# Three buffers of stacked rows, copies spread over three batches, and a rearranged opening with key rotations on VectorE

**Profiler page.** The page is one execution under the profiler, slowest core; times in us unless marked ns, Lnnn a source line. Parts: engine busy times, 40 slices in busy tenths (PEclk is TensorE's granted clock), DMA queues, the critical chain, the costliest instruction groups (busy, mean ns, idle before and its releaser), DMA issues.

```text
span 477.3 us, 13288 instructions
## 1 busy us (share of the span) xinstructions
PE 410.1 (86%) x3805; PEld 276.2 (58%) x3806; DVE 305.7 (64%) x1161; ACT 261.7 (55%) x582; POOL 248.1 (52%) x205
## 2 busy tenths in 40 slices
PE   6576989897989899898988785999599999999991
PEld 2233546464654656555565454777477777787871
DVE  6467688787888888777787542555565555555550
ACT  3231758686876867766665533564245554555540
POOL 4455024226454555445434356557866546886663
PEclk9756999899999989899787585999899999999997
DMA  6350414228287521504201322344444433444320
GB/s 183 81 117 20 124 47 119 62 67 233 65 235 221 155 67 45 156 20 134 66 25 45 82 66 45 44 75 68 96 57 57 59 47 51 61 61 55 36 28 0
DMA packets 57422, 39.07 MB, mean 82 GB/s; under 512 B 8819, under 2 KB 55158, under 8 KB 57366
## 3 DMA queue, kind: packets, MB, share of 16 engines
q1 hardware_dynamic: 43190, 28.47, 22.6%
q0 software_dynamic: 12736, 8.64, 12.9%
q10 hardware_dynamic: 1440, 1.25, 1.1%
HBM read 14.26 MB, written 11.75 MB: 54 GB/s over the span
## 4 chain that ended last, share of the span: by engine, by line
PE 64%; DVE 12%; issue 8%; ACT 7%; another core or an unknown queue 3%; SPq 2%; DMA 1%; ACTq 1%; POOLq 0%; POOL 0%; DVEq 0%
PE bank L1562 11%; PE bank L1540 9%; PE bank L1542 9%; PE bank L1331 5%; PE bank L1552 5%; PE bank L1358 3%; DVE nmx L815 3%; PE bank L1305 3%; PE bank L1363 2%; PE bank L1318 2%; ACT pt L570 2%; PE bank L1273 2%; SPq L248 2%; PE bank L1532 2%
## 5 line engine op out<-in xcount | busy, mean ns | idle before, releaser
L506 POOL DMA_INDIRECT out<-ys,yi x72 | 112.6, 1564 | 58.3 <-issue 31.1
L422 POOL DMA_INDIRECT slots_dram<-xr,slu x64 | 63.4, 991 | 64.7 <-ACT pt L570 50.5
L815 DVE TENSOR_REDUCE nmx<-bank 128x4 f32<-128x512 f32 x128 | 82.0, 682 | 7.7 <-PE bank L1305 7.0
L570 ACT ACTIVATE pt<-bank 128x512 f32<-128x512 f32 x128 | 72.4, 594 | 18.6 <-PE bank L1318 15.2
L1562 PEld LDWEIGHTS bank<-wf_sb,hT 128*128 128x128 f32 (+1 forms) x432 | 58.4, 196 | 35.4 <-issue 31.4
L1562 PE MATMUL bank<-wf_sb,hT 128*128 (+1 forms) x432 | 63.4, 284 | 16.3 <-DVE hT L1173 10.5
L1163 DVE TENSOR_TENSOR hh<-sg,bank 128x352 f32<-128x352 f32 x72 | 37.5, 521 | 52.0 <-ACT sg L706 24.7
L714 ACT ACTIVATE ys<-bank,yc 128x128 f32<-128x128 f32 x72 | 26.5, 368 | 71.8 <-PE bank L1562 35.0
L1540 PE MATMUL bank<-wf_sb,xT 128*128 x144 | 57.3, 481 | 0.2
L1331 PE MATMUL bank<-pt,v 128*9 128x128 f32 x1024 | 52.8, 291 | 3.7 <-ACT pt L570 2.6
L1542 PE MATMUL bank<-wf_sb,xT 128*128 x144 | 55.6, 468 | 0.0
(11 more groups left out here) (186 smaller groups left out, 719.5 us busy)
## 6 DMA issues: line engine op xcount, KB each, us to landing
qs<-parts SPq DMA_DIRECT2D x48, 128.0 KB
ks<-parts SPq DMA_DIRECT2D x42, 128.0 KB
xs<-slots_dram SPq DMA_DIRECT2D x72, 66.0 KB
wf_sb<-in_wup SPq DMA_DIRECT2D x8, 352.0 KB
x_sb<-in_x SPq DMA_DIRECT2D x8, 256.0 KB, 3.6
ctx_sb<-in_ctx_in SPq DMA_DIRECT2D x8, 256.0 KB
out<-x_sb SPq DMA_DIRECT2D x8, 256.0 KB, 2.4
out<-ys,yi POOLq DMA_INDIRECT x72
```

The lines of the kernel that those rows point to most:

```text
L422: nc.gpsimd.indirect_dma_start(out=slots_dram, out_offset=bass.IndirectOffsetOnAxis(ap=slu[:, c % 2, k, kk:kk + 1], axis=0), in_=xr[:, c % ...
L506: nc.gpsimd.indirect_dma_start(out=out.rearrange("b s d -> (b s) d"), out_offset=bass.IndirectOffsetOnAxis(ap=yi[:, r:r + 1], axis=0), in_ ...
L570: nc.scalar.activation(pt[:, 4 * g:4 * g + 4, :], STB[g % 2][:, :].rearrange("p (h s) -> p h s", h=4), ACT.Exp, scale=SCORE_SCALE).then_in ...
L815: nc.vector.tensor_reduce(nmx[:, b % 2, at:at + 4], SB[g % 2][:, :].rearrange("p (h s) -> p h s", h=4), AX.X, ALU.max, negate=True).then_i ...
```

**Starting point.**

- time, median of 3 runs: 477.48 us (476.99 to 480.26)
- profiled execution: its own time, its span: 479.14 us, 477.3 us
- TensorE (PE) busy: 410.1 us (86%)
- VectorE (DVE) busy: 305.7 us (64%)
- ScalarE (ACT) busy: 261.7 us (55%)
- GpSimd (POOL) busy: 248.1 us (52%)
- granted TensorE clock, mean: 0.905 of full

**Reference program.**

```python
q = _apply_rope(q); k = _apply_rope(k)          # x * cos + rotate_half(x) * sin
Q = split_heads(q @ Wq_w.T + Wq_b)
K = split_heads(k @ Wk_w.T + Wk_b)
V = split_heads(v @ Wv_w.T + Wv_b)
scores = einsum('bhqd,bhkd->bhqk', Q, K) / sqrt(8)
attn = softmax(scores, axis=-1)
out = einsum('bhqk,bhkd->bhqd', attn, V) ... @ Wo_w.T + Wo_b
...
x = x + tanh(g_xattn[0]) * xattn(layernorm(x), ctx_1024, ctx_1024, ...)
x = x + tanh(g_ffn[0]) * ffn(layernorm(x), norm_scale, w_router, w_up, w_down)   # top 2 of 8 experts, SiLU gate
```

**Modification.**

`qs` and `ks` get a third buffer. The twelve copies of chunk c + 1 were all issued in the batch u = 0 of chunk c; now the three of the queries' high part go out one batch earlier (u = 3 of the chunk before), the other queries' copies and the keys' high part at u = 0, and the keys' middle and low parts at u = 1. In the opening VectorE takes over the key rotations of chunks 0 and 1 and the low parts of chunk 0 from GpSimd; the normalisation of chunk 1, the projection of values, the bias sums and several waits are reordered; the dummy matmuls that stood as one block of 12 behind the scores of two batches are spread over other places.

```diff
--- before.py
+++ after.py
@@ -31,6 +31,7 @@
 COMBO_K = (0, 1, 2, 0, 1, 0)
 SLOT = 8
 NMAX = 2
+NST = 3
 ROWS = DK * SLOT - NMAX
 STACKED = 16 * 2 * len(COMBO_Q)
 HC = -(-H // 128)
@@ -44,7 +45,7 @@
 NT += -NT % R
 RW = 132
 NCA = 3 * 128
-WARM1, WARM2 = 24, 12
+WARM1, WARM2, WARM3, WARM4 = 24, 2, 16, 4
 NA = 5
 TA = (2 * NA * CT - E * 127) // 128 // R * R
 TILE0, TILES = (0, TA), (TA, NT - TA)
@@ -120,8 +121,8 @@
         qa, qb, ka, kb = (sb(n, [128, CT]) for n in ("qa", "qb", "ka", "kb"))
         r1 = sb("r1", [128, 2, CT])
         parts = sb("parts", [128, 2, 3, CT], BF16)
-        qs = sb("qs", [128, 2, NI, CT], BF16)
-        ks = sb("ks", [128, 2, NI, CT], BF16)
+        qs = sb("qs", [128, NST, NI, CT], BF16)
+        ks = sb("ks", [128, NST, NI, CT], BF16)
         v9 = sb("v9", [128, 2, CH, NH, DK + 1])
         nmx = sb("nmx", [128, 2, NH])
         mTs = sb("mTs", [NH, 2, NMAX, S], BF16)
@@ -245,12 +246,12 @@
             def stack(n, t, combos):
 
                 for m in combos:
-                    sp.dma_start((qs, ks)[t][m:128:SLOT, n % 2, :, :], parts[:, t, (COMBO_Q, COMBO_K)[t][m], :])\
+                    sp.dma_start((qs, ks)[t][m:128:SLOT, n % NST, :, :], parts[:, t, (COMBO_Q, COMBO_K)[t][m], :])\
                         .then_inc(stack_in[n % 2], 16)
 
             def stack_free(n):
-                if n >= 2:
-                    sp.wait_ge(pe_st, 16 * (n - 1))
+                if n >= NST:
+                    sp.wait_ge(pe_st, 16 * (n - NST + 1))
 
             def stack_q_high(n):
                 sp.wait_ge(a_hq, n + 1)
@@ -278,7 +279,7 @@
                 t0 = (b % CH) * S
                 for part in range(NMAX):
                     row = ROWS + part
-                    sp.dma_start(qs[row:128:64, b // CH % 2, :, t0:t0 + S], mTs[:, b % 2, part, :])\
+                    sp.dma_start(qs[row:128:64, b // CH % NST, :, t0:t0 + S], mTs[:, b % 2, part, :])\
                         .then_inc(m_in[b % 2], 16)
 
             def store(c):
@@ -296,15 +297,18 @@
                              (wr_sb[:, :], wr)):
                 sp.dma_start(dst, src).then_inc(w2_in, 16)
             load_x(2)
+            load_ctx(2)
+            load_x(3)
             sp.wait_ge(d_zero, 1)
             stack_q_high(0)
             stack_q_low(0)
-            load_ctx(2)
-            load_x(3)
+            sp.wait_ge(zeroed, 2)
+            stack_k_high(0)
+            maxima(0)
+            sp.wait_ge(zeroed, 8)
+            stack_q_high(1)
+            maxima(1)
             load_ctx(3)
-            maxima(0)
-            sp.wait_ge(zeroed, 6)
-            maxima(1)
 
             wf = wf_sb[:, :].rearrange("p (e w) -> p e w", e=E)
 
@@ -319,22 +323,23 @@
 
             for b in range(B):
                 c, u = b // CH, b % CH
+                if u == 3 and there(c + 2):
+                    stack_free(c + 2)
+                    stack_q_high(c + 2)
                 if u == 0 and there(c + 1):
-                    stack_free(c + 1)
-                    stack_q_high(c + 1)
+                    stack_q_low(c + 1)
+                    stack_k_high(c + 1)
+                if u == 1 and there(c + 1):
+                    stack_k_low(c + 1)
+                if real(b + 2):
+                    maxima(b + 2)
                 if u == 1 and there(c - 2):
                     store(c - 2)
                 if u == 2 and there(c + 4):
                     load_x(c + 4)
                     load_ctx(c + 4)
-                if u == 0 and there(c + 1):
-                    stack_q_low(c + 1)
-                    stack_k_high(c + 1)
-                    stack_k_low(c + 1)
                 if 8 <= b < 8 + E:
                     ffn_weights(b - 8)
-                if real(b + 2):
-                    maxima(b + 2)
 
             def pads():
 
@@ -434,25 +439,23 @@
                 for kk in range(2):
                     scatter(c, k, kk)
 
-            pool.dma_start(tok_sb[:, :, :], tokrow).then_inc(scattered[1], 16)
             nc.gpsimd.memset(mhalf[:, :, :], -0.5).then_inc(zeroed, 1)
+            nc.gpsimd.memset(ks[:, 0, :, :].bitcast(U32), 0x3F803F80).then_inc(zeroed, 1)
+            nc.gpsimd.memset(qs[:, 1, :, :].bitcast(U32), 0).then_inc(zeroed, 1)
             pool.wait_ge(zeroed, 1)
-            nc.gpsimd.memset(ks[:, 0, :, :].bitcast(U32), 0x3F803F80).then_inc(zeroed, 1)
-            pool.wait_ge(zeroed, 2)
             power(0)
             nc.gpsimd.memset(pad_sb[:, :], 0.0).then_inc(zeroed, 1)
-            pool.wait_ge(zeroed, 3)
+            pool.wait_ge(zeroed, 4)
             nc.gpsimd.memset(pad_sb[:, D:D + 1].bitcast(U32), PAD_ROW).then_inc(zeroed, 1)
-            pool.wait_ge(zeroed, 4)
+            pool.wait_ge(d_rs, 1)
+            nc.gpsimd.memset(ks[:, 1, :, :].bitcast(U32), 0x3F803F80).then_inc(zeroed, 1)
+            pool.wait_ge(zeroed, 6)
+            power(1)
             pool.wait_ge(c_in, 16 * NW0)
-            rotate_k(0)
-            power(1)
-            low(0, 0)
-            low(0, 1)
-            rotate_k(1)
             power(2)
-            nc.gpsimd.memset(qs[:, 1, :, :].bitcast(U32), 0).then_inc(zeroed, 1)
-            nc.gpsimd.memset(ks[:, 1, :, :].bitcast(U32), 0x3F803F80).then_inc(zeroed, 1)
+            nc.gpsimd.memset(qs[:, 2, :, :].bitcast(U32), 0).then_inc(zeroed, 1)
+            nc.gpsimd.memset(ks[:, 2, :, :].bitcast(U32), 0x3F803F80).then_inc(zeroed, 1)
+            pool.dma_start(tok_sb[:, :, :], tokrow).then_inc(scattered[1], 16)
             pool.dma_start(slots_dram[TRASH:TRASH + 128, :], pad_sb[:, :]).then_inc(scattered[0], 16)
             for r in range(R):
                 pool.dma_start(slots_dram[TRASH + 128 + r:TRASH + 129 + r, :], pad_sb[0:1, :]).then_inc(sent[r], 16)
@@ -610,7 +613,7 @@
                 act.wait_ge(d_top, c + 1)
                 nc.scalar.activation(ee[:, :, :], sub[:, :, :], ACT.Exp).then_inc(a_e, 1)
 
-            def stack_k_first(combos):
+            def stack_k_rest(combos):
 
                 for m in combos:
                     act.dma_start(ks[m:128:SLOT, 0, :, :], parts[:, 1, COMBO_K[m], :]).then_inc(stack_in[0], 16)
@@ -625,22 +628,20 @@
             transposed_x(0, HB)
             transposed_ctx(0, PR)
             act.wait_ge(c_in, 16 * NW0)
+            normalise(1)
             high(0, 0, STB[0])
+            act.wait_ge(w2_in, 16 * NW2)
+            values(0, SMALL)
+            middle(0, 0)
             high(0, 1, STB[1])
-            middle(0, 0)
+            transposed_x(1, HB)
+            transposed_ctx(1, PR)
             middle(0, 1)
             act.wait_ge(zeroed, 2)
-            act.wait_ge(a_hk, 1)
-            stack_k_first((0, 3, 5))
             act.wait_ge(a_mk, 1)
-            stack_k_first((1, 4))
-            normalise(1)
+            stack_k_rest((1, 4))
             act.wait_ge(p_lk, 1)
-            stack_k_first((2,))
-            act.wait_ge(w2_in, 16 * NW2)
-            values(0, SMALL)
-            transposed_x(1, HB)
-            transposed_ctx(1, PR)
+            stack_k_rest((2,))
             high(1, 0, HB)
             high(1, 1, PR)
             middle(1, 0)
@@ -753,17 +754,25 @@
 
         @block.vector
         def _(dve):
-            def bias_parts():
-
-                ch = Chain(dve, d_bo, 0)
-                ch.link(nc.vector.tensor_tensor(bop[:, 0, :], SMALL[0:3, 0:D], bo_sb[:, :], ALU.add))
-                ch.link(nc.vector.tensor_copy(bhigh[:, 0, :], bop[:, 0, :]))
-                ch.link(nc.vector.tensor_tensor(bop[:, 1, :], bop[:, 0, :], bhigh[:, 0, :], ALU.subtract))
-                ch.link(nc.vector.tensor_copy(bhigh[:, 1, :], bop[:, 1, :]))
-                ch.link(nc.vector.tensor_tensor(bhigh[:, 2, :], bop[:, 1, :], bhigh[:, 1, :], ALU.subtract))
-                ch.link(nc.vector.tensor_scalar(bop[:, 0, :], bhigh[:, 0, :], ident[0:3, 0:1], None, ALU.mult))
-                ch.link(nc.vector.scalar_tensor_tensor(bop[:, 1, :], bhigh[:, 1, :], ident[0:3, 1:2], bop[:, 0, :],
-                                                       ALU.mult, ALU.add))
+            bias = Chain(dve, d_bo, 0)
+
+            def bias_high():
+
+                dve.wait_ge(pe_bo, 1)
+                bias.link(nc.vector.tensor_tensor(bop[:, 0, :], SB[1][0:3, 0:D], bo_sb[:, :], ALU.add))
+                bias.link(nc.vector.tensor_copy(bhigh[:, 0, :], bop[:, 0, :]))
+                bias.link(nc.vector.tensor_tensor(bop[:, 1, :], bop[:, 0, :], bhigh[:, 0, :], ALU.subtract))
+
+            def bias_low():
+
+                bias.link(nc.vector.tensor_copy(bhigh[:, 1, :], bop[:, 1, :]))
+                bias.link(nc.vector.tensor_tensor(bhigh[:, 2, :], bop[:, 1, :], bhigh[:, 1, :], ALU.subtract))
+
+            def bias_rows():
+
+                bias.link(nc.vector.tensor_scalar(bop[:, 0, :], bhigh[:, 0, :], ident[0:3, 0:1], None, ALU.mult))
+                bias.link(nc.vector.scalar_tensor_tensor(bop[:, 1, :], bhigh[:, 1, :], ident[0:3, 1:2], bop[:, 0, :],
```

(69 more changed lines are left out.)

**After the run.** Change in run time: -2.5%.

The changed kernel takes 464.23 us (median of 10 runs, 461.74 to 468.28) against 478.09 us before (10 runs, 472.65 to 482.04): a ratio of 0.9746 with a 95% interval of 0.9699 to 0.9793, some 12 us by the ratio. Medians here are over all executions, while ratios leave out those over 1.5% above the fastest of their kernel, so the two can differ by some tenths of a per cent.

What follows compares the result with a forecast made beforehand. Beyond the serial opening the kernel was taken as paced by TensorE (410.1 of 477.3 us busy), so an earlier start should reach the end. Sum: 477.5 - 10 + 1 = 468.5 us, range 463.5 to 474 us.

Steps and rivals of the forecast that it cites:

- The opening is a serial chain, and TensorE's wait for chunk 1's normalised rows is its largest gap: Before the batch loop: the 5.86 us that TensorE stands idle for chunk 1's normalised rows would mostly go.
- The block of twelve dummy matmuls stood in the way: Ahead of the first scores by key: the block of 5.16 us, behind the scores of two batches, goes.
- The move of the key rotations and low parts to VectorE: In the opening: VectorE gets both key rotations and two remainders more, some 4 us; its chunk 1 rotations still end about 25 us.
- the queries' sine rotation: In the opening on VectorE: 1.75 us beside GpSimd's work, should lose about 1 us.
- The gain in the opening: At the first scores by key: start at 37 to 40 us instead of 48.92, so 9 to 12 us sooner.
- the second chunk's projections: TensorE in the opening: 6.5 us as before, placed at 29 to 31 us.
- the second chunk's transposes: TensorE in the opening: at about 18 us instead of 25.94.
- its rotations of chunk 1: VectorE in the opening: would end at about 25 us.
- The stretch from the first scores to the first scores by key: TensorE at the end of the opening: scores of two batches take 8 us as before, without the long dummy block behind them.
- A deduction of 2 us for the first batches: First batches of the loop: some 2 us lost to waits that reappear and a lower clock without the dummy block.
- The spread copies: In the loop: spreading the stacking copies saves 0 to 2 us, as waits for the maxima's rows cost TensorE 1.4 us.
- The strongest way to the other side: In the loop: late key copies lose 14 us against 10 won, giving 481 us; slower by over 1% got 0.06.

**Why the prediction was right, and where its sizes were off.**

The main cause of the shorter time is the rearranged opening, the work ahead of the loop that prepares chunks 0 and 1 of four batches each. With the new opening but two buffers and the old placing of the copies the kernel took 463.64 us, as the full change does (464.23 us); with the third buffer and the spread copies but the old opening it took 477.75 us, as before (477.87 us on the same chip; a ratio of 0.9957, with an interval from 0.991 to 1.0005).

- **The opening is a serial chain, and TensorE's wait for chunk 1's normalised rows is its largest gap: right.** Before, ScalarE normalised chunk 1 behind the casts and copies of chunk 0, and TensorE stood idle for 5.86 us. With only that normalisation and the copies around it moved forward on ScalarE the kernel fell from 475.94 to 470.10 us (ratio 0.9864), which is about half of the gain.
- **The block of twelve dummy matmuls stood in the way: right, but worth less than its length.** It took 5.16 us. With it alone left out, the first scores by key came 4.4 us sooner, yet the time fell only from 475.94 to 474.69 us. The first batch behind it then ran at the lower clock, with 2.05 us for the values' projection in place of 1.16, and its heads came only 1.5 us sooner.
- **The move of the key rotations and low parts to VectorE: its price was right, its gain was hardly counted.** The forecast put some 4 us more work on VectorE, and six steps of 0.67 to 0.69 us came; as a gain it booked about 1 us on the queries' sine rotation, which fell from 1.75 to 0.68 us. With the move undone, the first scores came 4.7 us later (30.01 against 25.33 us) and the time was 465.77 us against 464.23 us, which the intervals do not separate.
- **The gain in the opening was put at 9 to 12 us and was 16.6 us at the first scores by key, the first matmuls of the loop (32.28 against 48.92 us): the term that was mis-sized.** The forecast gave the second chunk's projections the 6.5 us that they had before, at a clock that stood for 27 of the 40 us from 10 to 50 us at its lower level. In the new opening the clock is at its upper level up to about 30 us, and they took about 3.7 us. The first chunk's projections gained nearly as much, 3.6 in place of 6.1 us, and the second chunk's transposes, forecast at 18 us, started right behind them at 15.8 us. VectorE too could start on the first chunk's projections at 15.1 in place of 17.7 us, and it ended its rotations of chunk 1 at 21.9 us where about 25 had been forecast. The stretch from the first scores to the first scores by key, put at 8 us, took 7.0 us. Without the new dummy matmuls, TensorE stood idle for 4.00 us ahead of the second chunk's projections, these ran at the lower clock (0.67 from 20 to 30 us) and the first scores by key came 2.0 us later. The Trainium skill says the same of the clock (TensorE: Matmul & The Clock Gate, What's actually happening): "the default state is throttled, and activity releases the throttle"; the granted clock here, 0.66 to 0.74 around the gaps before and 1.00 after, agrees.
- **A deduction of 2 us for the first batches: right in kind, too small.** The lead fell from 16.6 us at the first scores by key to 13.3 us at the transposed heads of batch 0, a matmul near the end of its attention. 2.4 us of that are one stretch at the lower clock (0.56 from 30 to 40 us). In the kernel with the same opening and two buffers this stretch had 1.00, and the heads came 2.4 us sooner. Its TensorE was not busier before (10.0 us from 10 to 20 us and 8.9 us from 20 to 30 us in both), so more idle time does not explain the drop, and what triggers it stays open. Of the three traces with the new opening and its dummies only this one shows it, and the loss did not last: at batch 24 the lead was 16.4 us, though at the last tile it was 13.2 us again.
- **The spread copies were put at 0 to 2 us: right.** Alone, with the third buffer, they moved the time by a ratio of 0.9957, with an interval that holds 1. TensorE had waited 1.4 us for the maxima's rows in the whole loop, and with the full change it waits 1.7 us for the keys' copies.
- **The strongest way to the other side, keys' copies that come a batch later and hold the next chunk's scores for 2 us in each of seven chunks: did not happen.** Those waits came to 1.7 us, three times, the longest 1.1 us.

That the time fell inside the range of 463.5 to 474 us is in part luck. By the forecast's own sum a gain of 16.6 us in the opening gives 461.9 us, below the range; the gain and the deduction were both put too small, and the two errors went against each other.

The parts that were run alone, 6.5 and 2 us by their ratios, leave 3.6 of the 12.1 us for the rest of the opening, if they add up, which was not run: the rotations on VectorE and the dummies in the gaps (1.5 and 1.3 us by the medians when undone, neither clear of noise), the bias sums and the earlier loads, which were not run by themselves. A single trace does not show how a gain of the opening comes through to the end: from the heads of batch 0 to those of batch 24 the eight traced executions took from 166.0 to 171.6 us. The one without the new dummies was 1.0 us behind that of the full change at batch 0, and 3.7 us ahead of it at the last tile (449.66 against 453.33 us).

**What to carry to other kernels.**

When the engine that bounds a kernel is fed by a serial opening, order the other engines by what that engine needs next: here the second chunk's normalisation and the copies behind it, ahead of the first chunk's casts, were worth half of the gain, by order alone. A dummy matmul is best put where the engine would stand idle anyway. A block of them on the chain delays the work behind it, and taking it out can give less than its length: here some 2 us for 5.16 us, with the first batch behind it at the lower clock. Before adding a buffer, add up what the bounding engine waits for it: 1.4 us in the loop promised little, and the third buffer with the spread copies gave no gain that is clear of noise.

**What the runs showed of the hardware.**

A short VectorE instruction can last until a GpSimd instruction beside it ends. In the kernel before, a step of the bias sums over 3 x 128 elements ran beside two memsets of GpSimd (timeline, GpSimd and VectorE):

```profile
32.40 1.80 POOL L454 MEMSET qs<- 128x2048 uint32 x1
...
32.70 3.31 DVE L764 TENSOR_SCALAR bop<-bhigh,con 3x128 f32<-3x128 bf16 x1
...
34.14 1.80 POOL L455 MEMSET ks<- 128x2048 uint32 x1
```

It took 3.31 us and ended at 36.01 us, right behind the second memset (35.94 us). In the kernel after, where GpSimd is idle at that point, the same step takes 0.27 us:

```profile
17.89 0.27 DVE L773 TENSOR_SCALAR bop<-bhigh,con 3x128 f32<-3x128 bf16 x1
```

A cast of 0.21 us took 1.17 us in the same way, beside GpSimd's low parts. The queries' sine rotation took 1.75 in place of 0.68 us beside GpSimd's key rotations, and ended 0.55 us behind the first of them, while the second still ran. Not every instruction is held: four steps of the bias sums, from 31.58 to 32.67 us, kept their 0.21 to 0.28 us, though most of them ran beside GpSimd's inverse deviation, and the maxima, which VectorE reads from PSUM, kept their 0.6 to 0.7 us beside the memsets of the kernel after. The Trainium skill (GPSIMD Engine Reference, Key points) says that GpSimd shares its SBUF interfaces with VectorE, with contention for VectorE's two-port modes and for instructions with two SBUF inputs. The rows agree with it in part: the sine rotation has two SBUF inputs and the maxima have none, but no row shows the mode of the others, and a subtraction with two SBUF inputs at 31.83 us was not held. The rows also show how long such a wait can be: here until the second of two GpSimd instructions had ended.
